# Moving the next stage's 16 transposing DMAs from the end of attention into the middle of the feed-forward part

### What does this kernel compute?

```python
def _L0_attn_ref(x, w_in, b_in, a, b, w_out, b_out):
    h = jnp.einsum('btd,ed->bte', x, w_in) + b_in
    A = jax.nn.sigmoid(a)
    def step(state, h_t):
        state = A * state + b * h_t
        return (state, state)
    init = jnp.zeros_like(h[:, 0])
    _, ys = jax.lax.scan(step, init, jnp.swapaxes(h, 0, 1))
    y = jnp.swapaxes(ys, 0, 1)
    return jnp.einsum('btd,ed->bte', y, w_out) + b_out

def _L0_ffn_ref(x, rail_maker, rail_up_proj, w_cproj):
    xr = x.reshape(b, t, RAILS, RAIL_W)
    y = jnp.einsum('btri,hrij->bthrj', xr, rail_maker)
    z = jnp.einsum('bthrj,hrkj->bthrk', y, rail_up_proj)
    h = jax.nn.gelu(z.reshape(b, t, -1), approximate=False)
    return h @ w_cproj.T

x = L0_attn_x        # (32, 2048, 1024) float32
x = x + _L0_attn_ref(_layernorm(x), ...)
x = x + _L0_ffn_ref(_layernorm(x), ...)
```

### Which lines change?

The call of `dma_tr_next` moves from the end of `attn_b` into the loop of `ffn`. There it is emitted at k = 16, when the second matmuls of chunks 0 to 63 (groups 0 to 7) and the weight load that follows group 7 have been emitted. `dma_tr_next` itself stays as it is. The call for stage 0's own transposes, ahead of the first attention part, stays where it was.

```diff
-    def attn_b(xbuf, tr_next):
+    def attn_b(xbuf):
...
         gelu_preload()
         pe_trF()
-        if tr_next:
-            dma_tr_next()
...
-    def ffn(st, xbuf):
+    def ffn(st, xbuf, tr_next):
...
             while done < 4 * k:
                 cproj(done)
                 done += 1
+            if k == 16 and tr_next:
+                dma_tr_next()
         while done < NCH:
             cproj(done)
             done += 1
...
-        attn_b(xbuf, st + 1 < nst)
-        ffn(st, xbuf)
+        attn_b(xbuf)
+        ffn(st, xbuf, st + 1 < nst)
```

### What did one profiled run look like?

How to read it: one execution, slowest core, us unless ns; L and a number is a source line. 1 busy time by engine, 2 the same in 40 slices (tenths; PEclk the granted TensorE clock), 3 DMA queues, 4 the chain that set the end, 5 groups by cost and what they waited for, 6 DMA issues and landing times.

```text
span 5343.5 us, 75525 instructions; the slowest of 8 cores (5324.7 to 5343.5 us)
## 1 busy us (share of the span) xinstructions
PE 4787.6 (90%) x24962; PEld 2098.0 (39%) x24962; DVE 731.3 (14%) x1394; ACT 1558.8 (29%) x5058; POOL 68.9 (1%) x101
## 2 busy tenths in 40 slices
PE   3554899999999999999999999999999999999999
PEld 1221344443444444434444444444444434444443
DVE  3300111110111111001111110111111101111110
ACT  0011233323333333333333323333333233333332
POOL 0000000000000000000000000000000000000000
PEclk9977899999999999999999999999999999999999
DMA  2499977777877778787777787877777778777777
GB/s 42 98 182 202 243 228 234 242 239 238 247 232 228 230 234 254 222 256 234 231 228 233 230 260 217 263 230 229 230 233 241 240 237 248 231 229 223 224 244 213
DMA packets 651491, 1201.99 MB, mean 225 GB/s; under 512 B 91856, under 2 KB 91872, under 8 KB 650992
## 3 DMA queue, kind: packets, MB, share of 16 engines
q1 hardware_dynamic: 614400, 1090.62, 68.5%
q0 software_dynamic: 36720, 106.56, 8.2%
HBM read 1150.97 MB, written 67.11 MB: 228 GB/s over the span
## 4 chain that ended last, share of the span: by engine, by line
PE 83%; DMA 7%; DVE 5%; issue 2%; ACT 2%; SPq 0%; DVEq 0%; POOL 0%; ACTq 0%; POOLq 0%
PE POUT L419 68%; PE PMM L440 5%; PE PMM L301 5%; DMA WSTR<-w_arr 5%; PE POUT L343 2%; PE PMM L392 2%; DVE STATS L357 1%; DVE XRES L351 1%; PE PMM L295 1%; ACT L372 1%; DMA w_bf<-WSTR 1%; PE PMM L208 1%; DVE XHF L281 1%; DMA EYEF<-eye_h 1%; ACT XHF L286 1%
## 5 line engine op out<-in xcount | busy, mean ns | idle before, releaser
L419 PE MATMUL POUT<-WSTR,HC 128*128 128x512 bf16 x16384 | 3795.8, 386 | 150.1 <-DMA WSTR<-w_arr 149.9
L419 PEld LDWEIGHTS POUT<-WSTR,HC 128*128 128x128 bf16 x16384 | 1542.6, 99 | 2039.5 <-issue 277.4
L449 ACT ACTIVATE HC<-PMM 128x256 bf16<-128x256 f32 x4096 | 1241.8, 392 | 2717.0 <-PE PMM L440 2714.0
L271 DVE TENSOR_SCALAR XHA<-XRES,STATS 128x1024 bf16<-128x1024 f32 x64 | 52.0, 813 | 3930.8 <-ACT STATS L266 3885.5
L440 PE MATMUL PMM<-XTF,M2Z 32*128 32x256 bf16 x4096 | 344.6, 284 | 3.6 <-ACT HC L449 1.4
L392 PE MATMUL PMM<-EYEF,XHF 128*128 128x128 f32 x512 | 116.4, 391 | 252.0 <-ACT XTF L396 231.4
L301 PE MATMUL PMM<-XTA,W_INS 128*128 128x256 bf16 x2048 | 271.3, 276 | 33.9 <-DMA XTA<-XHA 33.9
L440 PEld LDWEIGHTS PMM<-XTF,M2Z 32*128 32x128 bf16 x4096 | 121.7, 91 | 451.9 <-issue 444.4
L263 ACT ACTIVATE STATS<-STATS,CONSTS 128x1 f32<-128x1 f32 x128 | 37.7, 294 | 759.9 <-DVE STATS L261 759.5
L343 PE MATMUL POUT<-W_OUT,YBF 128*128 128x512 bf16 x1024 | 232.2, 380 | 0.0
L301 PEld LDWEIGHTS PMM<-XTA,W_INS 128*128 128x128 bf16 x2048 | 180.6, 98 | 83.9 <-issue 35.0
(11 more groups left out here) (46 smaller groups left out, 587.5 us busy)
## 6 DMA issues: line engine op xcount, KB each, us to landing
WSTR<-w_bf SPq DMA_DIRECT2D x496, 2048.0 KB, 11.1
XRES<-x_in POOLq DMA_DIRECT2D x32, 1024.0 KB, 9.1
WSTR<-w_arr POOLq DMA_DIRECT2D x16, 2048.0 KB, 26.2
w_bf<-WSTR SPq DMA_DIRECT2D x16, 2048.0 KB, 16.4
y_out<-XRES POOLq DMA_DIRECT2D x32, 1024.0 KB, 9.9
XTA<-XHA SPq DMA_TRANSPOSE x512, 3.9
WSTR<-w_inT POOLq DMA_DIRECT2D x1, 2048.0 KB, 18.1
W_OUT<-w_outT POOLq DMA_DIRECT2D x1, 2048.0 KB, 28.7
```

Source lines behind the costliest of these rows:

```text
L419: (lambda i, cc, sl, po, tb, eh: (lambda e: e.matmul(POUT[2 * tb + eh][:, :], HC[po][:, tb * TB:(tb + 1) * TB], WSTR[sl][:, cc * D + eh * ...
L449: (lambda pap, hpo: (lambda e: e.activation(HC[hpo][:, :], pap, AF.Gelu)))(pap, i % 8),
```

### What were the times without the change?

| what | value |
|---|---|
| time, median of 2 runs | 5440.79 us (5346.96 to 5534.61) |
| the profiled execution's own time | 5345.19 us |
| span of its slowest core | 5343.5 us (cores: 5324.7 to 5343.5) |
| TensorE (PE) busy | 4787.6 us, 90% |
| ScalarE (ACT) busy | 1558.8 us, 29% |
| VectorE (DVE) busy | 731.3 us, 14% |
| DMA queue with SyncE's transfers | 68.5% of 16 engines' span |
| mean transfer rate | 225 GB/s |
| largest item of the chain that ended last | TensorE, line 419: 68% |

### Faster or slower?

The kernel now needs 6.5% more time.

| | before | after |
|---|---|---|
| time, fastest run | 5346.96 us | 5694.22 us |
| ratio, 95% interval | 1 | 1.0645 (1.06 to 1.069) |
| span of the slowest core | 5343.5 us | 5695.7 us |
| granted clock, mean of the span, medians of the dies | 0.944, 0.945 | 0.930, 0.931 |
| PE busy | 90% | 85% |

The change makes the kernel 6.45% slower. The plain medians (5440.79 us of 2 runs before, 5814.0 us of 11 after) also hold runs in which a die was disturbed and ran at a lower granted clock; the fastest times and the ratio are of undisturbed runs. The bytes and the number of TensorE's matmuls (24962) are the same, so the new time is time spent waiting, or computing slower, and not new work.

The account below looks back on a forecast made before the run. TensorE was taken to set the time in steady state. About 9 us of wait plus 2 to 3 us of restart made 11 us in each of 30 stages, 330 us on 5345 us: 5675 us, range 5560 to 5800 us.

Parts of the forecast that it names:

- The old place costs nothing: End of attention: TensorE shows no wait on a weight load after 1500 us, so fewer transfers there gain 0.
- 16 transposes hold the queue 19.2 us: SyncE's queue between the weight loads of groups 10 and 11: one transpose holds it 1.2 us, 16 hold it 19.2 us.
- Load 11 lands 9.5 to 14.0 us after it leaves, and 22.7 us of work hide it: From the end of group 7: load 11 leaves at 19.8 us, lands at 29.3 to 33.8 us; computed work ends at 22.7 us.
- About 9 us of wait in a stage: TensorE waits for load 11 in each steady stage, 6.6 to 11.1 us, about 9.
- One wait in a stage, since loads 12 and 13 catch up: Loads 12 and 13 follow 5.7 and 7.5 us behind one another, within a group's 7.56 us, so only one wait.
- 2 to 3 us for the restart at the lower clock: Large matmuls behind each wait for load 11 restart at the lower clock, costing 2 to 3 us more a stage.
- Stage 0 adds little: The first stage, which waits for its own conversion of the weights, was to add little.
- The rival that the slack would cover the delay: Hold under 11 us, or load 11 landing in about 3 us: time stays 5345 us; chance of within 2% 0.06.
- The other rival: From the follow-up forecasts: the transposes' small packets slow weight transfers; in pairs, 5600 to 5700 us; no chance given.

### Why was the prediction right?

The forecast was 5675 us, from 5345 us plus 330 us, with a range of 5560 to 5800 us. The measured ratio of 1.0645, times 5347 us, is 5692 us, a loss of 345 us. The range held it. The mechanism was the forecast one; that the sum came so close is in part luck, as two of its terms were off in opposite directions.

**Main cause.** All 16 transposes stand in SyncE's in-order queue between the weight loads of groups 10 and 11. They hold it for 21.8 us on average, load 11 leaves too late for the three weight buffers to hide, and TensorE waits for it: 288.9 us in 30 waits of 8.45 to 12.36 us. Its large matmuls, slower behind these waits, add 58 us. With the transposes put back at the end of attention and only the loads of groups 11 and 12 issued about as late, the kernel took 1.065 times the time of before, the same loss. With the same 16 transposes in pairs behind eight loads it took 5353.65 us, and no core waited more than 1.2 us for those loads. Lateness is enough for the loss, and the transposes do no harm where they make no load late.

- **The old place costs nothing** (right, to within a few us). The trace before showed no wait of TensorE on a weight load after 1500 us. With the transposes left out altogether the ratio is 0.9984, with an interval of 0.9943 to 1.0024.
- **16 transposes hold the queue 19.2 us** (mechanism right, 12% short). The median of one is 1.23 us, but some take longer (in one stage three took 1.76, 1.76 and 2.25 us), so the sum over the 16 is 20.87 to 24.83 us. The estimate used the median where a sum needs the mean, 21.8 / 16 = 1.36 us. The trace before had already shown it: 15 transposes started between 1664.8 and 1683.8 us, 19.0 / 14 = 1.36 us apart. Load 11 left 0.16 us after the last transpose, though its buffer had been free for about 16 us (from 1826.2 + 7.56 to 1849.71 us). The Trainium skill, "DMA: Bandwidth & Descriptors", section "Anatomy of one DMA — SWDGE (gpsimd) path", says that a wait on a semaphore takes place on the sequencer that issues the DMA, ahead of dispatch. The trace agrees: the waits for a free buffer are those of SyncE's own queue, 100.5 us in 10 waits on TensorE between 1830 and 1990 us.
- **Load 11 lands 9.5 to 14.0 us after it leaves, and 22.7 us of work hide it** (right, at the low end). In one stage it left at 1849.71 us and TensorE started at 1860.42 us, 10.7 us later. Over the 30 stages it landed 9.1 to 10.8 us after it left, 9.8 us on average.
- **About 9 us of wait in a stage** (right). It is 288.9 / 30 = 9.6 us. The hold was 2.6 us longer than taken, and the landing was 2 us shorter than the middle of its range, so the two errors nearly cancel, which is luck.
- **One wait in a stage, since loads 12 and 13 catch up** (right): 30 waits on each of the 8 cores.
- **2 to 3 us for the restart at the lower clock** (right, at its low end). The 16 matmuls behind the 30 waits took 4.91 to 6.52 us, 5.78 us on average, against 3.63 us: 2.15 us in a stage, 64 us in all. Elsewhere a little came back: the busy time of all the large matmuls grew by 58 us (from 3793.2 to 3851.4 us on the same core).
- **Stage 0 adds little** (right). Its waits for the conversion went from 150.6 us to 157.5 us on the slowest core, and on the other seven by -9 to +11 us.

The sum is 288.9 + 58.2 + 6.9 = 354 us. On the same core, 2, the span went from 5339.3 to 5695.7 us, which is 356 us, so the account closes to 2 us. The rival that the slack would cover the delay needed a hold of the queue under 11 us. A kernel with only 8 of the transposes at that place, and the other 8 at the old one, shows this edge: a hold of 12.0 us in one stage, 11.5 us on average, and a slowest span 48 us above that of before instead of 352 us.

The other rival is that the traffic of the transposes slows the loads. The traces show nothing of it: load 11 landed 9.8 us after it left in the changed kernel and 10.1 us in the kernel in which it was only issued late, and with the transposes in pairs beside the loads the median landing of all weight loads was 10.6 us, against 11.1 us before.

### What carries over to other kernels?

A queue that streams weights has a budget for strangers: the work that the buffers cover, less the landing time of a load. Here the landing was 9.8 us on average for the load behind all 16 transposes and 12.3 us, in one stage, for the load behind only 8, so the budget was 22.7 - 12.3 = 10.4 to 22.7 - 9.8 = 12.9 us from one load to the next. Eight transposes, 11.5 us on average, already made TensorE wait 25 to 40 us over the span. What goes in between is counted by the time that it holds the queue (1.36 us each for these transposes), not by its bytes. If small DMAs must share such a queue, put them where no load is due, or a few behind each load; and where no engine waits on them, as here, there is next to nothing to win by moving them.

### What was not expected of the hardware?

The fall of TensorE's clock isn't a fixed price of a wait. In the kernel with only 8 transposes moved, a wait of 2.66 us was followed by 16 matmuls in 5.30 us, and one of 2.78 us in the next stage by 16 in 3.61 us, at full clock. In the changed kernel each of the 30 waits, of 8.45 us and more, was followed by slow matmuls. Nor does the length of the wait alone set it. The wait of 7.2 us behind the attention part was followed on core 2 by 16 matmuls in 5.3 to 5.5 us in 30 of 31 stages before the change, and after it by 3.6 us in 8 stages and by 4.8 to 6.4 us in the others. What else sets it these runs don't show. The Trainium skill, "TensorE: Matmul & The Clock Gate", section "Part 1: The HAM clock gate", describes two clock levels, 1.2 and 2.4 GHz, with activity releasing the lower one; the granted clock of 1.00 ahead of one wait of 11.35 us, 0.50 from 1854 to 1864 us and 1.00 again from 1867 us on agrees with that.

The same 16 transposes held the queue for 27.6 us on average at the end of attention, behind three weight loads issued together, and for 21.8 us in the feed-forward part behind one. Nearly all of the difference lies in the first of them. One stage before the change, in SyncE's timeline, first its first transpose alone and then all 16:

```profile
1811.58 7.67 SPq L380 DMA_TRANSPOSE XTA<-XHA  x1
...
1811.58 26.80 SPq L380 DMA_TRANSPOSE XTA<-XHA  x16
```

Over 30 stages the first one held the queue for 5.4 to 11.6 us, 7.2 us on average, and the other 15 for 1.36 us each, as in the changed kernel. That it waits there for the loads ahead of it is likely, but no run isolates it.
